# One load and one store for the four own rows of a late group in a mixture-of-experts kernel

**Profile.** The page is one execution under the profiler, slowest core; times in us unless marked ns, Lnnn a source line. Parts: engine busy times, 40 slices in busy tenths (PEclk is TensorE's granted clock), DMA queues, the critical chain, the costliest instruction groups (busy, mean ns, idle before and its releaser), DMA issues.

```text
span 586.1 us, 9625 instructions
## 1 busy us (share of the span) xinstructions
PE 568.5 (97%) x2594; PEld 280.3 (48%) x2594; DVE 412.4 (70%) x911; ACT 309.3 (53%) x595; POOL 172.5 (29%) x247
## 2 busy tenths in 40 slices
PE   5899999999999999999999999999999999999997
PEld 1224746556473444444434444444444465655646
DVE  2588788777887676667566666666664278797976
ACT  2667858243535676677676666666655221122220
POOL 0000000000344233323233322333200388776850
PEclk9999999999999999999999999999999999999999
DMA  8999949835638999999999999999993677989792
GB/s 284 401 385 377 334 144 323 286 109 181 229 83 186 245 264 252 262 260 263 228 251 247 259 210 232 247 233 261 237 203 100 231 235 232 369 314 349 239 328 82
DMA packets 176545, 145.86 MB, mean 249 GB/s; under 512 B 119728, under 2 KB 136112, under 8 KB 176496
## 3 DMA queue, kind: packets, MB, share of 16 engines
q1 hardware_dynamic: 165696, 109.85, 70.1%
q0 software_dynamic: 10800, 35.40, 20.3%
HBM read 89.24 MB, written 28.05 MB: 200 GB/s over the span
## 4 chain that ended last, share of the span: by engine, by line
PE 49%; DMA 14%; DVE 13%; SPq 9%; POOL 6%; ACT 5%; issue 4%; DVEq 0%; POOLq 0%; ACTq 0%
PE bank L1248 16%; PE bank L1182 14%; PE bank L1264 9%; PE bank L1197 6%; POOL wexp L575 5%; DMA htx<-in_xT 3%; SPq L448 3%; SPq L441 3%; PE bank L1161 2%; DMA wexp<-in_xT 2%; DVE wexp L806 2%; DMA htx<-in_w_up 2%; DMA htx<-gs_t 2%; DMA area<-in_w_up 1%; DVE gs_t L976 1%
## 5 line engine op out<-in xcount | busy, mean ns | idle before, releaser
L1264 PE MATMUL bank<-wexp,htx 128*128 x426 | 103.3, 379 | 2.9 <-issue 1.8
L1248 PE MATMUL bank<-wexp,xb 128*128 x432 | 99.0, 379 | 0.7 <-issue 0.7
L1248 PE MATMUL bank<-wexp,area 128*128 x420 | 96.4, 379 | 0.0
L1182 PE MATMUL bank<-xb,swgu 128*128 128x512 f16 x384 | 83.7, 379 | 0.4 <-DVE xb L853 0.4
L536 POOL COPY idx_e<-slot_tok 128x1 int32<-128x1 int32 x71 | 14.8, 209 | 235.1 <-DVE xb L988 119.4
L1182 PE MATMUL bank<-htx,swgu 128*128 128x512 f16 x384 | 83.7, 379 | 0.0
L540 POOL DMA_INDIRECT area<-in_x,idx_e x71 | 72.4, 1019 | 13.9 <-POOL idx_e L536 10.8
L575 POOL DMA_INDIRECT wexp<-slot_rows,idx_c x64 | 70.6, 1104 | 18.4 <-issue 11.6
L1264 PEld LDWEIGHTS bank<-wexp,htx 128*128 128x128 f16 x426 | 41.0, 98 | 55.1 <-issue 7.1
L1248 PEld LDWEIGHTS bank<-wexp,xb 128*128 128x128 f16 x432 | 41.7, 98 | 53.1 <-issue 4.0
L1248 PEld LDWEIGHTS bank<-wexp,area 128*128 128x128 f16 x420 | 40.8, 98 | 50.0 <-issue 1.5
(11 more groups left out here) (157 smaller groups left out, 687.4 us busy)
## 6 DMA issues: line engine op xcount, KB each, us to landing
slot_rows<-area SPq DMA_DIRECT2D x71, 256.0 KB, 3.6
htx<-in_xT SPq DMA_DIRECT2D x5, 1024.0 KB, 10.2
wexp<-in_w_gate SPq DMA_DIRECT2D x9, 512.0 KB, 8.8
wexp<-in_w_up SPq DMA_DIRECT2D x9, 512.0 KB, 9.6
area<-in_w_down SPq DMA_DIRECT2D x9, 512.0 KB, 5.8
wexp<-in_xT SPq DMA_DIRECT2D x4, 1024.0 KB, 13.9
acc<-in_xT SPq DMA_DIRECT2D x4, 1024.0 KB, 9.2
acc<-in_x SPq DMA_DIRECT2D x4, 1024.0 KB, 5.8
```

The source lines that it names most:

```text
L1182: last = mm(ps[b][:, :], swgu[:, which, wp, k, m * P:(m + 1) * P], xhl[:, xp, k, :], start=n == 0, stop=n == 3 * KH - 1)
L1248: last = mm(ps_gu[b][:, :], xts[b][:, xp * KH + k, :], w, start=n == 0, stop=n == 3 * KH - 1)
L1264: last = mm(ps_y[b][:, :], hts[:, b, hp * KM + m, :], w, start=n == 0, stop=n == 3 * KM - 1)
```

**Timings so far.**

| what | value |
|---|---|
| median of 3 runs | 591.35 us (591.05 to 592.6) |
| profiled execution: own time, span | 587.91 us, 586.1 us |
| TensorE (PE) busy | 568.5 us, 97% |
| VectorE (DVE) busy | 412.4 us, 70% |
| GpSimd (POOL) busy | 172.5 us, 29% |
| ScalarE (ACT) busy | 309.3 us, 53% |
| granted TensorE clock | 0.999 |

**Reference program.**

```python
def _moe_forward(hidden_states, g, ...):          # T = 4096 tokens, H = 512
    x = hidden_states.reshape(-1, h)
    logits = (x @ wt.T + jnp.repeat(g @ wg.T, s, axis=0)) / 2.0
    topk_w, topk_idx = jax.lax.top_k(jax.nn.softmax(logits), 2)   # 8 experts, 2 for each token
    topk_w = topk_w / (topk_w.sum(-1, keepdims=True) + 1e-20)
    y_all = (leaky(x @ w_gate[e]) * (x @ w_up[e])) @ w_down[e]    # inner width 256
    y = (y_all[topk_idx, token] * topk_w[..., None]).sum(1)
    p = (leaky(x @ sw_gate) * (x @ sw_up)) @ sw_down              # shared expert, width 512
    return y + p
x = x + _moe_forward(x, cond_64, ...)
```

**Patch.** The four loads of `z` become one of 1 MB, and the four stores become one of 1 MB, except in the last group. The load of `xa_late` (the transposed x of the group after this one, 1 MB) is issued ahead of that of `z`. VectorE's wait on the load of `z` is now for all of it; the load waits for all of the store before it, and the store for the addition to all four rows.

```diff
             def late(g, first=False, last=False):
-                for t in range(TPG):
-                    if not first:
-                        sp.wait_ge(z_out[t], g * 16 - 16 * EARLY)
-                    if first and t == 0:
-                        sp.wait_ge(exlo_ok, TILES)
-                    if first and t == TPG // 2:
-                        sp.wait_ge(ey_mm, TILES)
-                    sp.dma_start(z[:, t, :], x[bass.ds((g * TPG + t) * P, P), :]).then_inc(z_in[t], 16)
                 if not last:
                     sp.wait_ge(xhi_ok, g * KH + KH)
                     sp.wait_ge(xlo_ok, g * KH + KH)
-                    sp.dma_start(xa_late, xT_v[:, :, bass.ds(g * GT + GT, GT)]).then_inc(xa_in, 16)
+                    sp.dma_start(xa_late, xT_v[:, :, (g + 1) * GT:(g + 2) * GT]).then_inc(xa_in, 16)
+                if first:
+                    sp.wait_ge(exlo_ok, TILES)
+                    sp.wait_ge(ey_mm, TILES)
+                else:
+                    sp.wait_ge(z_out, 16 * (g - EARLY))
+                sp.dma_start(z, x[g * GT:(g + 1) * GT, :].rearrange("(t p) h -> p t h", p=P)).then_inc(z_in, 16)
                 if g == EARLY + 1:
                     sp.wait_ge(old_out, 16 * len(OLD_ROWS[0]))
                     sp.dma_start(acc[:, TPG:2 * TPG, :], out[0:GT, :].rearrange("(t p) h -> p t h", p=P)).then_inc(back_in, 16)
...
-                for t in range(TPG):
-                    sp.wait_ge(p_ok, g * TPG + (t + 1))
-                    sp.dma_start(out[bass.ds((g * TPG + t) * P, P), :], z[:, t, :]).then_inc(z_out[t], 16)
+                if last:
+                    for t in range(TPG):
+                        sp.wait_ge(p_ok, g * TPG + (t + 1))
+                        sp.dma_start(out[(g * TPG + t) * P:(g * TPG + t + 1) * P, :], z[:, t, :]).then_inc(z_last, 16)
+                else:
+                    sp.wait_ge(p_ok, (g + 1) * TPG)
+                    sp.dma_start(out[g * GT:(g + 1) * GT, :].rearrange("(t p) h -> p t h", p=P), z).then_inc(z_out, 16)
...
-                            dve.wait_ge(z_in[t], g * 16 - 16 * (EARLY - 1))
+                            dve.wait_ge(z_in, 16 * (g - EARLY + 1))
                             combine(z[:, t, :], c, q, q % YB, q // YB + 1)
```

More of the change, by code:

```diff
@@ L311, in moe_kernel @@
         half_ok, comb_ok = sem("half_ok"), sem("comb_ok")
-        z_in, z_out, old_out = sems("z_in", TPG), sems("z_out", TPG), sem("old_out")
+        z_in, z_out, z_last, old_out = sem("z_in"), sem("z_out"), sem("z_last"), sem("old_out")
         block = ctx.enter_context(nc.Block())
@@ L509, in late @@
                         sp.dma_start(out[c * P:(c + 1) * P, :], old_row(c)).then_inc(old_out, 16)
-                for t in range(TPG):
-                    sp.wait_ge(p_ok, g * TPG + (t + 1))
-                    sp.dma_start(out[bass.ds((g * TPG + t) * P, P), :], z[:, t, :]).then_inc(z_out[t], 16)
+                if last:
[5 more added lines that the diff above has]
+                    sp.dma_start(out[g * GT:(g + 1) * GT, :].rearrange("(t p) h -> p t h", p=P), z).then_inc(z_out, 16)
             for g in range(EARLY, NG):
                 late(g, first=g == EARLY, last=g == NG - 1)
-            for t in range(TPG):
-                sp.wait_ge(z_out[t], 16 * (NG - EARLY))
+            sp.wait_ge(z_out, 16 * (NG - EARLY - 1))
+            sp.wait_ge(z_last, 16 * TPG)
             sp.wait_ge(old_out, 16 * EARLY * TPG)
```

**Estimate beforehand.** The prediction took TensorE to bound the late groups. 591.35 us plus 5 in the second late group and 4 in the third made about 600; it forecast 599.5 us, 594 to 605 in 8 of 10 cases.

**Effect.** Run time went up by 1.8%.

The changed kernel takes 602.7 us (median of 4 runs, 600.28 to 604.45), the kernel before 591.62 us (4 runs beside it): a ratio of 1.0183, 95% interval 1.0144 to 1.0222, so 1.8% slower. The profiled execution took 603.14 us, with a span of 601.3 us. The two profiled executions differ by more than the medians, 15.2 us against 11.1: the one of before (587.91 us) was faster than its median, and 2.0 us had been lost before the late groups began.

What follows compares the result with a forecast made beforehand.

Steps and rivals of the forecast that it cites:

- The mechanism of the forecast: Late groups: store and reload of own rows land later as 1 MB each, VectorE stands still some 6 us, TensorE runs dry.
- the order of the loads: Transposed x loaded ahead of own rows: runs beside the 1 MB store, and may cost the first group up to 1 us.
- the chain of the late groups: Late groups: it runs through TensorE's matmuls with hardly a gap, except at 516.38, where a down product's last quarter waited for VectorE.
- TensorE bounds the late groups: Late groups: the change can gain little and costs something only where it holds VectorE up until TensorE runs dry.
- nine DMA issues: DMA queue: the change removes nine issues from a queue that isn't the bottleneck.
- the store would begin about 2 us later: Second late group: the store starts only after the fourth addition, about 2 us later than the first store before.
- A landing of 6 to 7 us for the store: Second late group: 1 MB is four times as much, with the transposed x loading beside it; the reload starts near 502.
- A landing of 7 to 9 us for the reload: Second late group: 1 MB, between a quarter's 6.5 us and 10.2 us for 1 MB; first own row there near 510.
- VectorE could give back only about 1 us: Second late group, before 516.38: VectorE has no more than about 1 us of its own waits to give back.
- TensorE's loss: TensorE loses about 5 us in the second late group; the same turnover costs about 4 us in the third.
- The last group lost nothing: Last group: the own rows come late enough to lose nothing.

**Why the prediction held, and where its terms were off.**

The forecast was a slowdown to 599.5 us, 594 to 605; measured were 602.7 us against 591.62, a loss of 11.1 us where 8 to 9 were forecast.

The main cause: the late groups have one buffer for their own rows, and the change makes it turn over as a whole. The load of 1 MB starts when the store of 1 MB has landed (7.56 us in the second late group), and the first row is usable when all of the load has (9.03 us). VectorE stood still for 8.18 and 6.63 us in two groups, and TensorE, which bounds the kernel there, ran out of work behind it. That this wait is the cause was shown by a kernel with a second buffer, in which each load of own rows could be issued a group earlier: with the large transfers and their number left as changed, and the transposed x still loaded ahead of the own rows, it took 591.59 us, a ratio of 1.0024 to before (0.9989 to 1.0059). Two things made the reload late, its size and its place behind the transposed x. Of the loss of 1.83%, four loads in place of one gave back 1.04 points, the old order 0.82, and both together 1.41.

The mechanism of the forecast held, but the order of the loads was left almost without a price: with the old order put back, the rest of the change cost 1.01% (0.62 to 1.39), about 6 us. That 11.1 us still lay inside the range owes something to its width.

Point by point:

- That the chain of the late groups ran through TensorE's matmuls was true only from 516.38 on. From about 460 to there it ran through GpSimd's gathers and VectorE; this is the last gather in it, of before:

```profile
505.01 6.97 DMA wexp<-slot_rows,idx_c
```

- TensorE bounds the late groups all the same: it was busy for 110.56 of the 111.61 us of the stretch compared.
- That nine DMA issues fall away was miscounted; it is 21, 12 loads (16 become 4) and 9 stores (16 become 7). Nothing else in the forecast hung on it.
- That the store would begin about 2 us later held: it was issued at 497.09 instead of 493.07, of which 2.0 us come from the later start of the late groups.
- A landing of 6 to 7 us for the store held roughly, with 7.56 and 6.14. Half of the reason given for it, that the load of the transposed x runs beside it, was not borne out: in a kernel with the whole store alone, where that load is issued 8 to 9 us after the store, the store still took 7.09 and 6.23 us.
- A landing of 7 to 9 us for the reload was the mis-sized term: 9.03 and 9.43 us. The transposed x, issued ahead of it, was still under way. The prediction named the new order only as a neighbour of the store and as up to 1 us in the first group, where the time from the first late group to the second stayed the same (26.43 and 26.45 us). Moved alone, with all else as before, the order made the kernel 0.86% slower (0.52 to 1.19): in the second late group the first own row then took 11.8 us from issue to use in place of 6.5.
- That VectorE could give back only about 1 us held: from its first own row to the end of its last split, on which TensorE waits, it took 12.59 us before and 11.46 after.
- Of TensorE's loss, forecast at 5 us in the second late group and 4 us in the third, 6.83 and 6.50 were measured in the profiled executions (from the start of one gate and up product to the next: 39.82 against 32.99, 38.14 against 31.64). The loss in the second group is the late row alone: a quarter of its down product (12 matmuls) ran for 5.49 us in place of 3.0 at a lowered clock, but it ended before the next one's data, so that its slowness cost nothing. In the third, the last quarter began after a wait of 4.07 us at a low clock and took 4.39 us to the next product instead of the 2.77 us that a quarter of the whole product (11.09 us) took before: some 1.6 us that the prediction had no term for.
- The last group lost nothing, as forecast (20.54 us between its two products, 20.55 before), and nor did the first.

Taken apart: the whole store alone cost 0.42% (0.05 to 0.79), the order alone 0.86%, and the two together, still with four loads, 0.79% (0.47 to 1.11); the load of 1 MB on top brings it to 1.83%. Whether the pieces add up the intervals do not tell (0.42 + 0.86 = 1.28 against 0.79). With the load of 1 MB kept, four stores in place of one brought back nothing that could be seen (1.0225, 1.0137 to 1.0313).

How a late row becomes lost time can be followed in the second late group. Counted from the start of its gate and up product, the first own row was used 7.95 us later in the changed kernel than before; VectorE made up 1.13 us of that (12.59 - 11.46), which leaves 6.82, and TensorE lost 6.83. With the whole store alone the row was 2.12 us late, and TensorE lost 0.99.

The Trainium skill, page "DMA: Bandwidth & Descriptors", section "Measured (HBM→SBUF, 128 partitions, SWDGE, issued from GpSimd)", advises batching transfers to 1 MiB or more for bandwidth. By that rule the change should be good. The stores of 1 MB landed in a median of 6.1 us, near the page's 6.15 us of busy time for a load of 1 MB; the loads, with other transfers beside them, took 9.0 us, and here that measurement decides. Over the stretch of the late groups bandwidth was not short: it moved 295 GB/s before and 265 after, at a DMA share of 0.88 and 0.80. It was short while the own rows landed: from 504.70 to 513.70 the changed kernel's DMA engines were full (share 1.04, 406 GB/s), with the transposed x still under way. The batch made one chain of two long landings out of four short ones that overlapped.

**What to carry to other kernels.**

The size of a transfer is also the unit in which its buffer comes free: before merging the pieces of a buffer that is stored and reloaded, add the landing of the whole store and of the whole load, and compare the sum with the time until the first piece is needed. If it does not fit, a second buffer makes the merge harmless, and without one the pieces had better stay apart. Within a queue, issue first what is needed first: a large load with a whole group of time to spare delayed a small one by 5 us in one of the late groups.

**What the runs showed of the hardware.**

A load of 256 KB issued 2.0 us after one of 1 MB on the same queue (the kernel before with only the order of the loads changed) was used 11.8 us after its issue, and the DMA engines were full meanwhile (share 1.01). With the large one behind it, in the kernel before, it took 6.5 us, and 4.0 us in the kernel with only the whole store, whose store had landed by then. The Trainium skill, page "DMA: Bandwidth & Descriptors", section "Queues, rings and completion order", says that each DMA engine takes the descriptors of a ring in their order; the traces agree with it.

In the changed kernel TensorE's clock fell where it had waited for 3.47 and 4.07 us (after the second wait it was 0.63 from 561.80 to 566.30). The rows around the first of these waits read (stretch, length, busy us of PE, PEld, DVE, ACT, POOL, granted clock, DMA share, GB/s):

```profile
508.80:514.80 6.00, 5.85 (x26) 4.51 (x24) 1.05 (x2) 0.00 (x0) 0.00 (x0) 1.00 1.04 406
514.80:518.10 3.30, 0.00 (x0) 0.00 (x0) 2.57 (x5) 1.21 (x2) 2.31 (x3) 0.89 0.71 243
518.10:523.60 5.50, 5.49 (x12) 3.80 (x12) 5.36 (x8) 0.00 (x0) 3.59 (x6) 0.50 0.56 185
523.60:528.10 4.50, 2.86 (x13) 2.17 (x12) 3.81 (x7) 3.08 (x5) 3.96 (x4) 0.93 0.79 229
```

The level of 0.50 is 1.2 GHz, and the 12 matmuls took 5.49 us there; after waits of about 1 us, before the change and with the second buffer, they took 3.0 us at 1.00. The Trainium skill, page "TensorE: Matmul & The Clock Gate", section "HAM oscillation — how this bites in real kernels", tells of kernels in which waits for data lower the clock of the matmuls that follow; the trace agrees. What such a drop costs depends on what comes next: here nothing in the second group, where the next operand was later still, and 1.6 us in the third.
